# Feed-forward of a transformer block: magnitudes for FP4 rounding from ScalarE, the rounding constant in one VectorE operation, the first turn of z behind group 27

## The chip, the core and the metric

The kernel runs on one core of a Trainium2 chip. The metric is the time of one execution on the device in microseconds. The core's engines work side by side, each through its own queue in order: TensorE (PE; its weight loads are shown as PEld), VectorE (DVE), ScalarE (ACT), GpSimd (POOL) and the queue that issues transfers (SP). They wait for each other by semaphores that are written out by hand.

## The reference

The block takes x of shape (4, 2048, 256) in fp32. Feed-forward quantises activations and weights to FP4 in blocks of 16 and multiplies the dequantised values.

```
def fp4_quant_dequant(x):            # blocks of 16 along the last axis
    scale = max(max|xb| / 6, 1e-12)
    xn = xb / scale
    idx = searchsorted(_MID, |xn|)   # grid 0, .5, 1, 1.5, 2, 3, 4, 6
    return _GRID[idx] * sign(xn) * scale
def fp4_linear(x, w): return einsum(quant(x), quant(w))
def ffn(x):                          # 256 -> 704 -> 256
    h = silu(fp4_linear(x, w_gate)) * fp4_linear(x, w_up)
    return fp4_linear(h, w_down)
x = x + 0.5 * ffn(layernorm(x), ...)
x = x + attention(layernorm(x), ...)     # 16 heads of 16
x = x + 0.5 * ffn(layernorm(x), ...)     # the same weights
```

## The kernel before

The program runs in stages: weights, first feed-forward (tag f1), projection, attention, and the merge (output projection added to x) that leads into the second feed-forward (f2). x stays in SBUF as 64 tiles of 128 rows by 256. The change touches `ffn_phase`, which both feed-forward stages use, and one constant of `Merge`.

Feed-forward is a software pipeline over the tiles. Each engine has a function `step(i, q, live)` that issues its part of several tiles; `live(k)` says whether tile i + k exists, and q = i % 2 picks the buffer. Per tile the work is:

- ScalarE normalises x to z (L469). VectorE makes the block scale of z: maxima (L508), scale (L513), its inverse (L516). These three are called the z chain here. GpSimd multiplies z by the inverse, which gives zs (L589).
- zs is rounded to the FP4 grid by adding and subtracting a constant that depends on each element's exponent. VectorE makes that constant from zs: the exponent by a bitwise and (L546), then max with 1 and times 1.5 * 2^22 (L552). GpSimd adds it (L575, called zr), subtracts it (L577) and multiplies by the scale (L581, zq).
- TensorE turns zq (L641), ScalarE copies the turn out (L463), TensorE multiplies by the gate and up weights (L656), ScalarE takes silu (L475), VectorE multiplies by up (L519, h).
- VectorE makes the block scale of h (L527, L535, and the inverse L538), scales h (L541, called hs), makes its constant (L549, L555) and adds it (L558, the sum). GpSimd subtracts it (L586, hr) and multiplies by the scale (L594, hq). TensorE turns hq (L613) and multiplies by the down weights (L624, L630); VectorE adds to x (L523) and, in the first stage, takes statistics (L530).

In one step i VectorE works on z of tile i + 3, h of tile i and x of tile i - 4. The order on its queue is z chain, h, x, scale of h, hs, then the constants of z and h in turns, then the sum. The first product of a tile waits for h of the tile before, since both use the same PSUM banks.

In the merge, VectorE adds 32 groups of two tiles to x while TensorE projects them, up to six groups ahead; `STEP_AFTER` puts feed-forward steps -4 to -1 behind groups 12, 15, 18 and 21. TensorE's part of step -1 is the turn of z of tile 0.

Of the kernel before, what the change touches and what calls it, by code (L numbers as in the profile page):

```python
# [22 lines left out]
ALU = mybir.AluOpType  # L23
ACT = mybir.ActivationFunctionType
# [3 lines left out]
I32 = mybir.dt.int32  # L28

P = 128  # L30
D = 256
I = 704
# [14 lines left out]
EXPONENT = 0x7F800000  # L47

ROUNDER = 1.5 * 2.0**22

# [339 lines left out]
def ffn_phase(nc, m, tag, out, lead=None, tail=None):  # L392

    with ExitStack() as ctx:
        def sb(name, shape, dt=F32):
            return ctx.enter_context(nc.sbuf_tensor(f"{name}_{tag}", shape, dt))

        def sem(name):
            return ctx.enter_context(nc.semaphore(f"{name}_{tag}"))
# [5 lines left out]
        z, zs = (sb(n, [P, 2, D]) for n in ("z", "z_scaled"))  # L405
        spare = m.va[:, 7 * S:]
        zq = spare[:, 0:2 * D].rearrange("p (a d) -> p a d", a=2)
        zM, zr = (sb(n, [P, D]) for n in ("z_rounder", "z_rounded"))
        small = spare[:, 2 * D + 2 * I:]
        zamax = small[:, 0:XB]  # L410
        zscale, zinv = (small[:, (1 + 2 * k) * XB:(3 + 2 * k) * XB].rearrange("p (a b) -> p a b", a=2) for k in range(2))
# [1 line left out]
        silu = sb("silu", [P, I])  # L413
        h, hr = (sb(n, [P, I]) for n in ("h", "h_rounded"))
        hs = sb("h_scaled", [P, 2, I])
        hM = sb("h_rounder", [P, 2, I]) if out is None else m.factor[:, 0:2 * I].rearrange("p (a i) -> p a i", a=2)
        hq = spare[:, 2 * D:2 * D + 2 * I]
        hamax, hinv = small[:, 5 * XB:5 * XB + HB], sb("h_inv", [P, HB])
        hscale = sb("h_scale", [P, 2, HB])
# [5 lines left out]
        ps_dn = bank("ps_dn", [P, 2, 512])  # L425

        z_ready, z_step, z_scaled = sem("z_ready"), sem("z_step"), sem("z_scaled_ready")
        m_step, pool_z = sem("m_step"), sem("pool_z_step")
        zT_turned, zT_kept = sem("zT_turned"), sem("zT_kept")
        gu_done, silu_done, h_step, hr_ready, hq_ready = (sem(n) for n in ("gu_done", "silu_done", "h_step", "hr_ready", "hq_ready"))  # L430
        hT_turned, hT_kept, main_done, dn_done, x_done = (sem(n) for n in ("hT_turned", "hT_kept", "dn_main_done", "dn_done", "x_done"))
# [1 line left out]
        stored = sem("stored")  # L433
        AHEAD, TURN, DOWN, UPDATE = 4, 2, 3, 4
        Z_STEPS = 3
        M_STEPS = 2
        PZ_STEPS = 3
        H_STEPS = 8
        gate = ps_gu[:, 0:2, 0:HW]
        up = ps_gu[:, 2:4, 0:HW]  # L440

# [13 lines left out]
        with nc.Block() as block:  # L455
            @block.scalar
            def _(act):
                def step(i, q, live):
                    if live(1):
                        act.wait_ge(zT_turned, i + 2)  # L460
                        if live(-1):
                            act.wait_ge(gu_done, i)
                        nc.scalar.copy(zT[:, 1 - q, :], ps_zT).then_inc(zT_kept, 1)  # L463
                    if live(4):
                        if lead is not None:
                            lead.wait_norm(act, i + 4)
                        if live(2):
                            act.wait_ge(z_scaled, i + 3)
                        nc.scalar.activation(z[:, q, :], m.x[:, i + 4, :], ACT.Identity,  # L469
                                             bias=m.shift[:, bass.ds(i + 4, 1)], scale=m.rstd[:, bass.ds(i + 4, 1)]).then_inc(z_ready, 1)  # L470
                    if live(0):
                        act.wait_ge(gu_done, i + 1)
                        if live(-1):
                            act.wait_ge(h_step, (i - 1) * H_STEPS + 1)
                        nc.scalar.activation(halves(silu[:]), gate, ACT.Silu, scale=1.0 / SHRINK).then_inc(silu_done, 1)  # L475
                    if live(-TURN):
                        act.wait_ge(hT_turned, i - TURN + 1)
                        t = i - TURN
                        if live(-TURN - 2):
                            act.wait_ge(dn_done if t % 2 else main_done, t - 1 if t % 2 else t // 2)  # L480
                        c = chunks(t)
                        nc.scalar.copy(hT[:, c[0] * P:(c[-1] + 1) * P], ps_hT[:, 0:len(c) * P]).then_inc(hT_kept, 1)

                if lead is None:
                    for i in range(-AHEAD, 0):
                        at(step, i)
                else:
                    lead.scalar(act, lambda i: at(step, i))
                for i in range(NT + UPDATE):
                    at(step, i)  # L490
                    if tail is not None:
                        tail.scalar(act, i)

            @block.vector
            def _(dve):
                def step(i, q, live):
# [5 lines left out]
                    def link(k):  # L502

                        dve.wait_ge(h_step, i * H_STEPS + k)

# [8 lines left out]
                    if z3:  # L514
                        dve.wait_ge(z_step, (i + 3) * Z_STEPS + 2)
                        nc.vector.reciprocal(zinv[:, 1 - q, :], zscale[:, 1 - q, :]).then_inc(z_step, 1)  # L516
                    if here:
                        dve.wait_ge(silu_done, i + 1)
                        nc.vector.tensor_tensor(halves(h[:]), up, halves(silu[:]), ALU.mult).then_inc(h_step, 1)  # L519
# [19 lines left out]
                    if here:  # L539
                        link(4)  # L540
                        nc.vector.tensor_tensor(blocks_of(hs[:, q, :]), blocks_of(h[:]), spread(hinv[:], I), ALU.mult).then_inc(h_step, 1)  # L541
                    if z3:
                        dve.wait_ge(z_scaled, i + 4)
                        if live(2):
                            dve.wait_ge(pool_z, (i + 2) * PZ_STEPS + 2)
                        nc.vector.tensor_scalar(zM[:].bitcast(I32), zs[:, 1 - q, :].bitcast(I32), EXPONENT, None, ALU.bitwise_and).then_inc(m_step, 1)  # L546
                    if here:
                        link(5)
                        nc.vector.tensor_scalar(hM[:, q, :].bitcast(I32), hs[:, q, :].bitcast(I32), EXPONENT, None, ALU.bitwise_and).then_inc(h_step, 1)  # L549
                    if z3:  # L550
                        dve.wait_ge(m_step, (i + 3) * M_STEPS + 1)
                        nc.vector.tensor_scalar(zM[:], zM[:], 1.0, ROUNDER, ALU.max, ALU.mult).then_inc(m_step, 1)  # L552
                    if here:
                        link(6)
                        nc.vector.tensor_scalar(hM[:, q, :], hM[:, q, :], 1.0, ROUNDER, ALU.max, ALU.mult).then_inc(h_step, 1)  # L555
                    if here:
                        link(7)
                        nc.vector.tensor_tensor(hs[:, q, :], hs[:, q, :], hM[:, q, :], ALU.add).then_inc(h_step, 1)  # L558

                if lead is None:  # L560
                    for i in range(-AHEAD, 0):
                        at(step, i)
# [7 lines left out]
            @block.gpsimd  # L570
            def _(pool):
                def step(i, q, live):
                    if live(3):
                        pool.wait_ge(m_step, (i + 4) * M_STEPS)
                        nc.gpsimd.tensor_tensor(zr[:], zs[:, 1 - q, :], zM[:], ALU.add).then_inc(pool_z, 1)  # L575
                        pool.wait_ge(pool_z, (i + 3) * PZ_STEPS + 1)
                        nc.gpsimd.tensor_tensor(zr[:], zr[:], zM[:], ALU.subtract).then_inc(pool_z, 1)  # L577
                        pool.wait_ge(pool_z, (i + 3) * PZ_STEPS + 2)
                        if live(1):
                            pool.wait_ge(zT_turned, i + 2)  # L580
                        nc.gpsimd.tensor_tensor(blocks_of(zq[:, 1 - q, :]), blocks_of(zr[:]), spread(zscale[:, 1 - q, :], D), ALU.mult).then_inc(pool_z, 1)  # L581
                    if live(0):
                        pool.wait_ge(h_step, (i + 1) * H_STEPS)
                        if live(-1):
                            pool.wait_ge(hq_ready, i)
                        nc.gpsimd.tensor_tensor(hr[:], hs[:, q, :], hM[:, q, :], ALU.subtract).then_inc(hr_ready, 1)  # L586
                    if live(4):
                        pool.wait_ge(z_step, (i + 5) * Z_STEPS)
                        nc.gpsimd.tensor_tensor(blocks_of(zs[:, q, :]), blocks_of(z[:, q, :]), spread(zinv[:, q, :], D), ALU.mult).then_inc(z_scaled, 1)  # L589
                    if live(0):  # L590
                        pool.wait_ge(hr_ready, i + 1)
                        if live(-2):
                            pool.wait_ge(hT_turned, i - q)
                        nc.gpsimd.tensor_tensor(blocks_of(hq[:, q * I:(q + 1) * I]), blocks_of(hr[:]), spread(hscale[:, q, :], I), ALU.mult).then_inc(hq_ready, 1)  # L594

                if lead is None:
                    for i in range(-AHEAD, 0):
                        at(step, i)
                else:
                    lead.gpsimd(pool, lambda i: at(step, i))  # L600
                for i in range(NT + UPDATE):
                    at(step, i)
# [616 lines left out]
class Merge:  # L1219
# [5 lines left out]
    LASTG = B * H // GROUP - 1  # L1225
    NORM_AFTER = PER_BATCH - 1
    STEP_AFTER = {12: -4, 15: -3, 18: -2, 21: -1}

    def __init__(self, nc, m, norm, ctx):
        self.nc, self.m, self.norm = nc, m, norm  # L1230
# [30 lines left out]
    def tensor(self, pe, step):  # L1261
        nc, m = self.nc, self.m
        for i in range(self.NG):
# [8 lines left out]
                    last = nc.tensor.matmul(self.bank(i)[:, t, :], m.group(b * KD + k)[:, tile * P:(tile + 1) * P],  # L1272
                                            m.w_outT[:, k, :], start=(k == 0), stop=(k == KD - 1))
            last.then_inc(self.y_done, 1)
            if self.STEP_AFTER.get(i) == -1:
                step(-1)

    def scalar(self, act, step):
# [104 lines left out]
```

## Time and profile before

| What | Value |
|---|---|
| Median of 3 runs | 4094.99 us (4093.78 to 4096.86) |
| Profiled execution, its own time | 4097.73 us |
| Its span, first to last instruction | 4096.0 us |
| TensorE busy | 3990.7 us, 97% |
| VectorE busy | 3760.6 us, 92% |
| ScalarE busy | 2443.8 us, 60% |
| GpSimd busy | 1017.6 us, 25% |
| Granted TensorE clock, mean | 0.991 |

Busy shares are means over stages that differ: feed-forward takes some 540 us at each end of the run, attention most of the middle. Rows of a timeline give start and length of an instruction in us; an instruction that stands blocked counts as running, so a long row can be work or a wait inside it.

### The profile page before, as it was taken

The page shows a single profiled execution, that of the slowest core. Times are in us where ns is not written, and L with a number is a line of the kernel's source. Part 1 is how long each engine was busy: PE and PEld are TensorE (multiplying, and loading weights), DVE is VectorE, ACT ScalarE, POOL GpSimd, SP SyncE. Part 2 cuts the span into 40 slices and gives each one's busy share as a digit, 9 for nine tenths or more (in the row PEclk, how much of TensorE's full clock was granted, in tenths as well). Part 3 has the DMA queues.
Part 4 walks back from the last instruction along what each step waited for, and adds up shares of the span by engine and source line. Part 5 has one row for each costly group of instructions (what it writes and reads, how often), then busy time and mean ns, then how long its engine had stood idle before and what let it go on. Part 6 is the DMA issues. An engine that isn't in the chain of part 4 may idle for free. (4 is left out here: it accounts for less than half of the span.)

```text
span 4096.0 us, 108789 instructions
## 1 busy us (share of the span) xinstructions
PE 3990.7 (97%) x46221; PEld 2262.9 (55%) x46221; DVE 3760.6 (92%) x6366; ACT 2443.8 (60%) x2778; POOL 1017.6 (25%) x1154
## 2 busy tenths in 40 slices
PE   3999999999999999999999999999999999899999
PEld 2777765547864444444444444444444444677776
DVE  7999994699999999999999999999999996799998
ACT  2222225477777777777777777777777778222222
POOL 3777763300000000000000000000000000277776
PEclk7999999999999999999999999999999999999999
DMA  3000003310010011011101001011000100100000
GB/s 142 1 1 1 1 1 116 118 55 22 26 36 21 29 31 29 21 30 32 27 23 35 26 21 41 21 30 31 29 22 26 35 22 12 41 11 21 16 16 21
DMA packets 77790, 126.96 MB, mean 31 GB/s; under 512 B 27704, under 2 KB 56824, under 8 KB 75512
## 3 DMA queue, kind: packets, MB, share of 16 engines
q1 hardware_dynamic: 77304, 119.99, 9.9%
q8 instruction: 364, 5.96, 0.6%
q14 instruction: 122, 1.00, 0.1%
HBM read 73.20 MB, written 36.96 MB: 27 GB/s over the span
## 5 line engine op out<-in xcount | busy, mean ns | idle before, releaser
L1120 DVE TENSOR_REDUCE stats<-ps_b 128x1 f32<-128x512 f32 x4016 | 2487.3, 682 | 102.0 <-PE ps_b L1169 1.7
L1107 ACT ACTIVATE probs<-ps_s 128x1024 f32<-128x1024 f32 x2048 | 1983.7, 1022 | 650.5 <-PE ps_s L1203 650.5
L1169 PE MATMUL ps_b<-w_ffn 96*32 96x512 bf16 x10688 | 1099.4, 381 | 3.2 <-PEq L785 2.9
L1181 PE MATMUL ps_o<-probs,w_qkvT 128*32 128x512 f32 x8192 | 1081.3, 592 | 0.6 <-ACT probs L1107 0.6
L1203 PE MATMUL ps_s<-w_ffn 99*32 99x512 bf16 x10752 | 969.2, 380 | 0.5 <-ACT probs L1107 0.5
L656 PE MATMUL ps_gu_f<-w_ffn,zT_f 128*128 128x352 f32 x2048 | 641.2, 467 | 14.2 <-DVE h_f L519 9.5
L1203 PEld LDWEIGHTS ps_s<-w_ffn 99*32 99x32 bf16 x10752 | 348.2, 98 | 385.4 <-issue 201.7
L1169 PEld LDWEIGHTS ps_b<-w_ffn 96*32 96x32 bf16 x10688 | 345.2, 96 | 378.1 <-issue 181.2
L1169 PE MATMUL ps_b<-K,Q 96*32 96x512 bf16 x5376 | 551.1, 381 | 0.2
L1203 PE MATMUL ps_s<-Q,K 99*32 99x512 bf16 x5632 | 505.8, 381 | 2.1 <-ACT probs L1107 2.1
L656 PEld LDWEIGHTS ps_gu_f<-w_ffn,zT_f 128*128 128x128 f32 x2048 | 383.8, 192 | 217.9 <-issue 13.0
L717 POOL TENSOR_TENSOR w_ffn<-w_ffn 128x16 bf16<-128x16 f32 x64 | 14.1, 221 | 1802.4 <-DVE w_ffn L1126 1794.1
L1181 PEld LDWEIGHTS ps_o<-probs,w_qkvT 128*32 128x32 f32 x8192 | 293.5, 111 | 169.2 <-ACT probs L1107 1.6
L475 ACT ACTIVATE silu_f<-ps_gu_f 128x704 f32<-128x704 f32 x128 | 97.0, 758 | 382.0 <-PE ps_gu_f L656 376.6
L1203 PEld LDWEIGHTS ps_s<-Q,K 99*32 99x32 bf16 x5632 | 182.2, 98 | 209.9 <-issue 102.8
L1169 PEld LDWEIGHTS ps_b<-K,Q 96*32 96x32 bf16 x5376 | 170.7, 96 | 190.6 <-issue 89.4
L541 DVE TENSOR_TENSOR h_scaled_f<-h_f,h_inv_f 128x704 f32<-128x704 f32 x128 | 227.6, 1778 | 4.4
L463 ACT COPY zT_f<-ps_T_f 128x256 f32<-128x256 f32 x128 | 47.8, 374 | 255.7 <-PE ps_T_f L641 255.7
L1067 POOL COPY w_qkvT<-v_then_heads 128x256 f32<-128x256 f32 x64 | 25.4, 397 | 699.4 <-PE ps_o L1181 699.4
L594 POOL TENSOR_TENSOR v_then_heads<-h_rounded_f,h_scale_f 128x704 f32<-128x704 f32 x128 | 177.6, 1387 | 0.6
L575 POOL TENSOR_TENSOR z_rounded_f<-z_scaled_f,z_rounder_f 128x256 f32<-128x256 f32 x128 | 119.2, 931 | 224.4 <-DVE z_rounder_f L552 224.4
L577 POOL TENSOR_TENSOR z_rounded_f<-z_rounded_f,z_rounder_f 128x256 f32<-128x256 f32 x128 | 157.7, 1232 | 10.0
(157 smaller groups left out, 3365.9 us busy)
## 6 DMA issues: line engine op xcount, KB each, us to landing
w_ffn<-qk_parts_dram SPq DMA_DIRECT2D x84, 192.0 KB
w_ffn<-qk_parts_dram SPq DMA_DIRECT2D x84, 128.0 KB
x_res<-in_L_attn_x SPq DMA_DIRECT2D x4, 2048.0 KB, 20.4
qk_parts_dram<-factor SPq DMA_DIRECT2D x32, 256.0 KB, 2.9
qk_parts_dram<-w_ffn SPq DMA_DIRECT2D x32, 256.0 KB, 3.2
qk_parts_dram<-first_group SPq DMA_DIRECT2D x32, 256.0 KB, 2.5
factor<-denom_dram SPq DMA_DIRECT2D x64, 128.0 KB, 5.0
out<-x_res SPq DMA_DIRECT2D x16, 512.0 KB, 2.6
```

What stands on the lines that cost most here:

```text
L463: nc.scalar.copy(zT[:, 1 - q, :], ps_zT).then_inc(zT_kept, 1)
L475: nc.scalar.activation(halves(silu[:]), gate, ACT.Silu, scale=1.0 / SHRINK).then_inc(silu_done, 1)
L541: nc.vector.tensor_tensor(blocks_of(hs[:, q, :]), blocks_of(h[:]), spread(hinv[:], I), ALU.mult).then_inc(h_step, 1)
L575: nc.gpsimd.tensor_tensor(zr[:], zs[:, 1 - q, :], zM[:], ALU.add).then_inc(pool_z, 1)
L577: nc.gpsimd.tensor_tensor(zr[:], zr[:], zM[:], ALU.subtract).then_inc(pool_z, 1)
L594: nc.gpsimd.tensor_tensor(blocks_of(hq[:, q * I:(q + 1) * I]), blocks_of(hr[:]), spread(hscale[:, q, :], I), ALU.mult).then_inc(hq_ready, 1)
L656: last = nc.tensor.matmul(ps_gu[:, c, 0:HW], zT[:, q, k * P:(k + 1) * P], m.w_guT[:, k, c * HW:(c + 1) * HW], start=(k == 0), stop=(k == K ...
L1107: nc.scalar.activation(probs[:, (2 * kt + half) % 4, :], ps_s[:, half, :], ACT.Exp, scale=float(DH) ** -0.5).then_inc(exped, 1)
L1120: nc.vector.tensor_reduce(mx[:, s, k // 4, bass.ds(k % 4, 1)], ps_b[:, bank, :], AX.X, ALU.max).then_inc(bank_free, 1)
L1169: last = nc.tensor.matmul(ps_b[j:j + STRIP, bank, :], Q[s][0:PAIRS, qt * P + j:qt * P + j + STRIP], K[s][0:PAIRS, kb * 512:(kb + 1) * 512] ...
L1181: last = nc.tensor.matmul(ps_o[32 * c:32 * c + 32, :], V[s][:, kt, :], probs[:, (2 * kt + c // 2) % 4, (c % 2) * 512:(c % 2 + 1) * 512], s ...
L1203: last = nc.tensor.matmul(ps_s[j:j + STRIP, half, (c % 2) * 512:(c % 2 + 1) * 512], K[s][:, kt * P + j:kt * P + j + STRIP], Q[s][:, c * 51 ...
```

## The change

It has four parts. ScalarE makes the magnitudes of zs and hs (`z_abs`, `h_abs`). VectorE then makes each constant in one operation, max(|v|, 1.5) * 2^22, in the place of bitwise and, max and multiply; the element's full magnitude stands where its exponent stood, and the grid that results is still the one of the reference. VectorE's constants and the sum move from the end of step i to behind the z chain of step i + 1, ahead of h. In the merge, TensorE's turn of z of tile 0 moves from behind group 21 to behind group 27.

```diff
+FLOOR, UNIT = 1.5, 2.0**22
...
-        zM, zr = (sb(n, [P, D]) for n in ("z_rounder", "z_rounded"))
+        zA, zr = (sb(n, [P, D]) for n in ("z_abs", "z_rounded"))
...
# scalar, behind z's normalising and ahead of silu
+                    if live(2):
+                        act.wait_ge(z_scaled, i + 3)
+                        if live(1):
+                            act.wait_ge(pool_z, (i + 1) * PZ_STEPS + 2)
+                        nc.scalar.activation(zA[:], zs[:, q, :], ACT.Abs).then_inc(z_abs, 1)
+                    if live(-1):
+                        act.wait_ge(h_step, (i - 1) * H_STEPS + 5)
+                        nc.scalar.activation(hA[:, 1 - q, :], hs[:, 1 - q, :], ACT.Abs).then_inc(h_abs, 1)
...
# vector, behind the z chain and ahead of h
+                    if live(2):
+                        dve.wait_ge(z_abs, i + 3)
+                        nc.vector.tensor_scalar(zA[:], zA[:], FLOOR, UNIT, ALU.max, ALU.mult).then_inc(z_rounder, 1)
+                    if live(-1):
+                        dve.wait_ge(h_abs, i)
+                        nc.vector.tensor_scalar(hA[:, 1 - q, :], hA[:, 1 - q, :], FLOOR, UNIT, ALU.max, ALU.mult).then_inc(h_step, 1)
+                        dve.wait_ge(h_step, (i - 1) * H_STEPS + 6)
+                        nc.vector.tensor_tensor(hs[:, 1 - q, :], hs[:, 1 - q, :], hA[:, 1 - q, :], ALU.add).then_inc(h_step, 1)
...
# vector, at the end of the step
-                    if z3:
-                        dve.wait_ge(z_scaled, i + 4)
-                        if live(2):
-                            dve.wait_ge(pool_z, (i + 2) * PZ_STEPS + 2)
-                        nc.vector.tensor_scalar(zM[:].bitcast(I32), zs[:, 1 - q, :].bitcast(I32), EXPONENT, None, ALU.bitwise_and).then_inc(m_step, 1)
-                    if here:
-                        link(5)
-                        nc.vector.tensor_scalar(hM[:, q, :].bitcast(I32), hs[:, q, :].bitcast(I32), EXPONENT, None, ALU.bitwise_and).then_inc(h_step, 1)
-                    if z3:
-                        dve.wait_ge(m_step, (i + 3) * M_STEPS + 1)
-                        nc.vector.tensor_scalar(zM[:], zM[:], 1.0, ROUNDER, ALU.max, ALU.mult).then_inc(m_step, 1)
-                    if here:
-                        link(6)
-                        nc.vector.tensor_scalar(hM[:, q, :], hM[:, q, :], 1.0, ROUNDER, ALU.max, ALU.mult).then_inc(h_step, 1)
-                    if here:
-                        link(7)
-                        nc.vector.tensor_tensor(hs[:, q, :], hs[:, q, :], hM[:, q, :], ALU.add).then_inc(h_step, 1)
...
# gpsimd: zr waits for z's one operation
-                        pool.wait_ge(m_step, (i + 4) * M_STEPS)
+                        pool.wait_ge(z_rounder, i + 4)
...
# merge
+    TURN_AFTER = 27
...
-            if self.STEP_AFTER.get(i) == -1:
+            if i == self.TURN_AFTER:
                 step(-1)
```

VectorE's queue in the first feed-forward, from hs of one tile to h of the next. Before:

```order
L541 TENSOR_TENSOR h_scaled_f<-h_f,h_inv_f 128x704
L546 TENSOR_SCALAR z_rounder_f<-z_scaled_f 128x256
L549 TENSOR_SCALAR h_rounder_f<-h_scaled_f 128x704
L552 TENSOR_SCALAR z_rounder_f<-z_rounder_f 128x256
L555 TENSOR_SCALAR h_rounder_f<-h_rounder_f 128x704
L558 TENSOR_TENSOR h_scaled_f<-h_scaled_f,h_rounder_f 128x704
L508 TENSOR_REDUCE v_then_heads<-z_f 128x16
L513 TENSOR_SCALAR v_then_heads<-v_then_heads 128x16
L516 RECIPROCAL v_then_heads<-v_then_heads 128x16
L519 TENSOR_TENSOR h_f<-ps_gu_f,silu_f 128x704
```

The same stretch of VectorE's queue with the change (line numbers of the changed kernel: L559 is hs, L518 to L526 the z chain, L529 and L532 the constants, L534 the sum, L537 h; behind h stand L541 x, L545 and L553 the scale of h):

```order
L559 TENSOR_TENSOR h_scaled_f<-h_f,h_inv_f 128x704
L518 TENSOR_REDUCE v_then_heads<-z_f 128x16
L523 TENSOR_SCALAR v_then_heads<-v_then_heads 128x16
L526 RECIPROCAL v_then_heads<-v_then_heads 128x16
L529 TENSOR_SCALAR z_abs_f<-z_abs_f 128x256
L532 TENSOR_SCALAR h_abs_f<-h_abs_f 128x704
L534 TENSOR_TENSOR h_scaled_f<-h_scaled_f,h_abs_f 128x704
L537 TENSOR_TENSOR h_f<-ps_gu_f,silu_f 128x704
```

Two instructions are gone, and the z chain stands ahead of the constants and the sum instead of behind them.

ScalarE's queue for one tile of the first feed-forward, with what each row waits for. Before:

```order
L463 COPY zT_f<-ps_T_f 128x256 [waits gu_done_f1,zT_turned_f1]
L469 ACTIVATE z_f<-x_res,shift,rstd 128x256 [waits z_scaled_ready_f1]
L475 ACTIVATE silu_f<-ps_gu_f 128x704 [waits h_step_f1,gu_done_f1]
L482 COPY hT_f<-ps_T_f 128x768 [waits dn_done_f1,hT_turned_f1]
```

The same tile on ScalarE with the change:

```order
L465 COPY zT_f<-ps_T_f 128x256 [waits gu_done_f1,zT_turned_f1]
L471 ACTIVATE z_f<-x_res,shift,rstd 128x256 [waits z_scaled_ready_f1]
L477 ACTIVATE z_abs_f<-z_scaled_f 128x256 [waits pool_z_step_f1,z_scaled_ready_f1]
L480 ACTIVATE h_abs_f<-h_scaled_f 128x704 [waits h_step_f1]
L485 ACTIVATE silu_f<-ps_gu_f 128x704 [waits h_step_f1,gu_done_f1]
L492 COPY hT_f<-ps_T_f 128x768 [waits dn_done_f1,hT_turned_f1]
```

Both magnitudes come in between z's normalising and silu; no load of another function table appears among these rows. GpSimd's queue keeps its order, with other names of operands and semaphores.

## Rows read from the trace of the kernel before

**Rows 1.** Busy times in two stretches of steady feed-forward (window, length; per engine busy, instructions; clock).
```profile
110.00:570.00 460.00, 460.00 (x1991) 327.40 (x1990) 450.32 (x841) 132.82 (x224) 357.77 (x337) 1.00 0.00 1
3590.00:4050.00 460.00, 460.00 (x1991) 327.50 (x1990) 448.37 (x786) 132.85 (x224) 357.79 (x338) 1.00 0.04 16
```

**Rows 2.** Timeline, PE: gate/up products, first stage tiles 3, 61; second stage 60, 61, 62.
```profile
101.32 4.97 PE L656 MATMUL ps_gu_f<-w_ffn,zT_f 128*128 128x352 f32 x16
...
577.65 4.90 PE L656 MATMUL ps_gu_f<-w_ffn,zT_f 128*128 128x352 f32 x16
...
4048.20 4.97 PE L656 MATMUL ps_gu_f<-w_ffn,zT_f 128*128 128x352 f32 x16
...
4056.76 4.90 PE L656 MATMUL ps_gu_f<-w_ffn,zT_f 128*128 128x352 f32 x16
...
4064.53 4.90 PE L656 MATMUL ps_gu_f<-w_ffn,zT_f 128*128 128x352 f32 x16
```

**Rows 3.** Timeline, first feed-forward, one steady tile: start, length, engine, line, instruction.
```profile
308.70 1.55 DVE L541 TENSOR_TENSOR h_scaled_f<-h_f,h_inv_f 128x704 f32<-128x704 f32 x1
...
310.18 0.28 DVE L546 TENSOR_SCALAR z_rounder_f<-z_scaled_f 128x256 int32<-128x256 int32 x1
...
310.82 0.28 DVE L552 TENSOR_SCALAR z_rounder_f<-z_rounder_f 128x256 f32<-128x256 f32 x1
...
311.02 0.52 DVE L555 TENSOR_SCALAR h_rounder_f<-h_rounder_f 128x704 f32<-128x704 f32 x1
311.18 0.94 POOL L575 TENSOR_TENSOR z_rounded_f<-z_scaled_f,z_rounder_f 128x256 f32<-128x256 f32 x1 [1.67 <-DVE z_rounder_f L552]
...
311.57 1.30 DVE L558 TENSOR_TENSOR h_scaled_f<-h_scaled_f,h_rounder_f 128x704 f32<-128x704 f32 x1
...
313.52 0.25 DVE L516 RECIPROCAL v_then_heads<-v_then_heads 128x16 f32<-128x16 f32 x1
...
313.69 0.83 DVE L519 TENSOR_TENSOR h_f<-ps_gu_f,silu_f 128x704 f32<-128x704 f32 x1
...
314.11 1.69 POOL L586 TENSOR_TENSOR h_rounded_f<-h_scaled_f,h_rounder_f 128x704 f32<-128x704 f32 x1
...
315.89 0.54 DVE L535 TENSOR_SCALAR h_scale_f<-v_then_heads 128x44 f32<-128x44 f32 x1
316.33 1.40 POOL L594 TENSOR_TENSOR v_then_heads<-h_rounded_f,h_scale_f 128x704 f32<-128x704 f32 x1
```

**Rows 4.** Line L541 over the whole run: duration ns min/median/max.
```profile
L541 DVE TENSOR_TENSOR h_scaled_f<-h_f,h_inv_f x128: 891/1556/2133, 86.1 to 4081.3; 128x704 f32<-128x704 f32 x128
```

**Rows 5.** Timeline, second feed-forward, tile 4: VectorE and GpSimd around L535.
```profile
3588.14 1.68 POOL L586 TENSOR_TENSOR h_rounded_f<-h_scaled_f,factor 128x704 f32<-128x704 f32 x1
...
3589.50 0.36 DVE L535 TENSOR_SCALAR h_scale_f<-v_then_heads 128x44 f32<-128x44 f32 x1
3589.77 0.62 POOL L589 TENSOR_TENSOR z_scaled_f<-z_f,v_then_heads 128x256 f32<-128x256 f32 x1
...
3590.35 1.39 POOL L594 TENSOR_TENSOR v_then_heads<-h_rounded_f,h_scale_f 128x704 f32<-128x704 f32 x1
3590.35 2.13 DVE L541 TENSOR_TENSOR h_scaled_f<-h_f,h_inv_f 128x704 f32<-128x704 f32 x1
```

**Rows 6.** Timeline, first steps, GpSimd idle: first and last of the z chain.
```profile
67.99 0.42 DVE L508 TENSOR_REDUCE v_then_heads<-z_f 128x16 f32<-128x256 f32 x1 [0.93 <-ACT z_f L469]
...
68.65 0.25 DVE L516 RECIPROCAL v_then_heads<-v_then_heads 128x16 f32<-128x16 f32 x1
```

**Rows 7.** Groups by line, ScalarE, SBUF to SBUF (xcount | busy us, mean ns).
```profile
L814 ACT CAST w_ffn<-qk_rest 128x2048 bf16<-128x2048 f32 x8 | 15.2, 1902 | 2.4 <-DVE qk_rest L911 2.4
...
L799 ACT CAST first_group<-qk_rest 128x1024 bf16<-128x1024 f32 x2 | 2.1, 1045 | 2.6 <-DVE qk_rest L911 2.6
```

**Rows 8.** Timeline, merge, VectorE: start of step -2, and the next group.
```profile
3530.91 0.40 DVE L508 TENSOR_REDUCE v_then_heads<-z_f 128x16 f32<-128x256 f32 x1
...
3533.08 0.68 DVE L1290 TENSOR_TENSOR x_res<-ps_dn_f,x_res 128x512 f32<-128x512 f32 x1
```

More of the change, by code:

```diff
@@ L415, in ffn_phase @@
         hs = sb("h_scaled", [P, 2, I])
-        hM = sb("h_rounder", [P, 2, I]) if out is None else m.factor[:, 0:2 * I].rearrange("p (a i) -> p a i", a=2)
+        hA = sb("h_abs", [P, 2, I]) if out is None else m.factor[:, 0:2 * I].rearrange("p (a i) -> p a i", a=2)
         hq = spare[:, 2 * D:2 * D + 2 * I]
@@ L427, in ffn_phase @@
         z_ready, z_step, z_scaled = sem("z_ready"), sem("z_step"), sem("z_scaled_ready")
-        m_step, pool_z = sem("m_step"), sem("pool_z_step")
+        z_abs, h_abs, z_rounder, pool_z = (sem(n) for n in ("z_abs_ready", "h_abs_ready", "z_rounder_ready", "pool_z_step"))
         zT_turned, zT_kept = sem("zT_turned"), sem("zT_kept")
@@ L435, in ffn_phase @@
         Z_STEPS = 3
-        M_STEPS = 2
         PZ_STEPS = 3
-        H_STEPS = 8
+        H_STEPS = 7
         gate = ps_gu[:, 0:2, 0:HW]
@@ L573, in step @@
                     if live(3):
-                        pool.wait_ge(m_step, (i + 4) * M_STEPS)
-                        nc.gpsimd.tensor_tensor(zr[:], zs[:, 1 - q, :], zM[:], ALU.add).then_inc(pool_z, 1)
+                        pool.wait_ge(z_rounder, i + 4)
+                        nc.gpsimd.tensor_tensor(zr[:], zs[:, 1 - q, :], zA[:], ALU.add).then_inc(pool_z, 1)
                         pool.wait_ge(pool_z, (i + 3) * PZ_STEPS + 1)
-                        nc.gpsimd.tensor_tensor(zr[:], zr[:], zM[:], ALU.subtract).then_inc(pool_z, 1)
+                        nc.gpsimd.tensor_tensor(zr[:], zr[:], zA[:], ALU.subtract).then_inc(pool_z, 1)
                         pool.wait_ge(pool_z, (i + 3) * PZ_STEPS + 2)
@@ L585, in step @@
                             pool.wait_ge(hq_ready, i)
-                        nc.gpsimd.tensor_tensor(hr[:], hs[:, q, :], hM[:, q, :], ALU.subtract).then_inc(hr_ready, 1)
+                        nc.gpsimd.tensor_tensor(hr[:], hs[:, q, :], hA[:, q, :], ALU.subtract).then_inc(hr_ready, 1)
                     if live(4):
```

## Prediction

> **What bounds the kernel now.** I read the windows first. In 460 us of either feed-forward stage TensorE is busy throughout, VectorE 450.32 us and GpSimd 357.77 us [rows 1]. Ends of matmuls are modelled, so a full TensorE says little, and both stages issue the same 1991 of its instructions in that time: they run at the same pace. That pace comes from the starts of the gate/up products: tiles 3 to 61 of the first stage take 577.65 - 101.32 = 476.33 us, 8.21 per tile [rows 2]. TensorE's own need is visible at the end of the second stage: the long step 60 to 61 takes 8.56, and the short step 61 to 62, for which z is finished and VectorE has less to do, takes 7.77 [rows 2]. A pair is 16.33 then and 16.43 in steady state. So TensorE waits only 0.05 us per tile, and could give back at most 2 stages x 58 tiles x 0.05 = 5.8 us. It is a close second bound, not the first.
>
> The first bound shows in the timeline of one tile, VectorE and GpSimd read together [rows 3]. L555 ends at 311.54, and L575, issued earlier, ends 0.58 behind it, at 312.12. L558, issued at 311.57, ends 0.75 behind L575, at 312.87. L541 takes 0.89 us at best and 2.13 at worst for one shape [rows 4], and ends 0.74 behind hq, issued in the same hundredth (92.48 against 91.74) [rows 5]. These VectorE instructions and GpSimd's take turns. The reader is to see one chain through both engines: hs ends 310.25; rounding constants until 311.54 (1.29); zr until 312.12 (0.58); the sum L558 until 312.87 (0.75); L577 and zq until hr starts at 314.11 (1.24); hr and zs until hq starts at 316.33 (2.22); hq until 317.73 (1.40); the next hs 0.74 later. The sum is 8.22, the whole period.
>
> **The change, part by part.** *Rounding constants.* L546, L549, L552, L555 go; one operation for z and one for h stay (the same kind and shapes as L552 and L555). VectorE loses one 0.28 and one 0.52 us instruction per tile, together 0.64, the distance from the start of L546 to that of L552 [rows 3]. Were VectorE's total the bound, 0.64 a tile would be the gain; the chain decides instead. *Order.* The new step has L518, L523, L526 (the z chain), then the two constants, then the sum. Before, the z chain ran behind the sum, while GpSimd worked on L577 and zq, and cost the chain nothing. Now GpSimd has finished hq when hs ends and can do nothing before zr, and zr waits for z's constant, behind the z chain. From the end of hs to the end of h's constant:
> - before 1.29 [rows 3];
> - after: the first instruction starts 0.07 before hs ends, as L546 does; the z chain from its first to its last start takes 0.66 when GpSimd is idle [rows 6]; the next instruction starts 0.17 later, as L519 behind L516; h's constant 0.20 later, as L555 behind L552; it takes 0.52 [rows 3]. -0.07 + 0.66 + 0.17 + 0.20 + 0.52 = 1.48.
>
> Everything behind it (zr, sum, L577, zq, hr, zs, hq) keeps order and operands. So the chain grows by 0.19 us per tile.
>
> *Does hs still wait for hq?* The z chain no longer stands between the sum and h, so VectorE reaches L535 (now L553) about 0.8 us earlier against the sum: L519 to L535 is 2.20 [rows 3], and 312.80 + 2.20 = 315.00, while hr ends at 315.80. So it will stand behind hr, as it does in [rows 5]: hr ends at 3589.82, L535 at 3589.86, zs at 3590.39, and hs and hq are issued together at 3590.35. There hq went first and hs took 2.13. I found four such tiles, two at the start of each stage, and hq won all four; in the second stage's steady tiles hs also loses. I take it that hs keeps losing, so the last 0.74 stays. The Trainium skill ("SBUF — State Buffer", Who interferes with whom) says that VectorE and GpSimd share a port pair under an exclusive lock and that issue order decides who blocks; the trace agrees with the lock (0.74 behind hq), and by the page a few hundredths more for VectorE would turn the order, which is rival A.
>
> *Magnitudes on ScalarE.* It is busy 132.82 of 460 us. Its SBUF-to-SBUF copies take 1.045 for 1024 and 1.902 for 2048 columns [rows 7], so 0.84 ns a column and 0.19 fixed: an estimate of 0.78 for 704 and 0.40 for 256 columns. h's magnitude starts when hs ends and is there 0.78 plus two handovers of about 0.04 later, 0.86; VectorE wants it at -0.07 + 0.66 + 0.17 + 0.20 = 0.96. z's magnitude is made from a tile scaled a step before. So both cost nothing, covered by the z chain; the cover is 0.10 us thin. Bounds: nothing, and rival B. What now stands behind a late magnitude on ScalarE is silu, and h waits for silu; but TensorE needs 8.17 of a longer period, so its product, and silu with it, comes no later against h than now.
>
> *GpSimd and TensorE.* Only operand names and semaphores change; h now ends at 312.80 + 0.83 = 313.63 on the clock of [rows 3], zq still near 314.11, so the turn of z, which stands ahead of the product on TensorE's queue, becomes what TensorE waits for. That wait lies inside the longer period and costs nothing of its own.
>
> *Merge and ends.* In the merge VectorE is what the product of tile 0 waits for. Step -2 costs it 2.17 now, with the wait for zs [rows 8]. Step -3 shrinks to the z chain (0.66 + 0.20 = 0.86, saves 1.3), step -2 to 1.06 (saves 1.1). Step -1 needs the magnitude of tile 1, which on ScalarE stands behind the copy of the first turn, now behind group 27: between a gain of 1.1 and a loss of the step's length, 2.2; I take a loss of 0.6, about the middle. Merge: -1.8. The first tiles of each stage need two magnitudes in series in place of an instruction of 0.28; +0.7 per stage, bounds 0 and 1.5. The last tile of each stage has h's magnitude (0.78 and handovers) in place of a 0.52 instruction: +0.3 each. All ends: -1.8 + 1.4 + 0.6 = +0.2, bounds -3 and +4.
>
> **Sum.** 58 tiles x 2 stages x 0.19 = 22.0; with the ends 22.2. The profiled execution took 4097.73 us, its span 4096.00 and 1.73 around it, so 4119.9; it was 2.74 above the median of the runs shown, 4094.99. Against that median I predict 4117.2, so 4117 us, 0.5% slower. What a measurement here can tell from no change is about 0.2%, 8.2 us.
>
> **Rivals.**
> A. *hs gets in ahead of hq.* Then hq overlaps the z chain, the shared chain falls below 8.2, and TensorE's 8.17 per tile is left: -5.8 and the ends +0.2, 4089. For it: the two are issued within 0.01 us. Against it: four of four in exactly this place, in both stages. It decides if L553 ends some hundredths sooner behind hr. This is the other side, and even it stays within 0.2%, since TensorE's floor caps any gain; to be faster by over 8.2 us the merge would have to add its full 3.5 (1.3 + 1.1 + 1.1) at no cost elsewhere.
> B. *h's magnitude comes late.* With twice the fixed part that the copies show (0.38 in place of 0.19) it takes 0.97 and is there at 1.05: h's constant moves by 0.1; beyond 1.12 (z's constant 0.28 long from 0.76, and a handover) zr goes first and the constant, L577 and the sum reorder, some 0.15 more than the main case. 0.10 to 0.15 x 116 = 12 to 17 us on top: 4129 to 4134.
> C. *The change does nothing to the pace*, because another wait already holds 8.21 and the added 0.19 disappears in it: ends alone, 4095. For it speaks only the tight match of TensorE and VectorE; against it, that the chain sums to the period without slack.
>
> **Chances and range.** Main case 0.72 (own range 4111 to 4123), A 0.10, B 0.12, C 0.06. The range 4104 to 4136 takes in main, B and the bounds of the ends, and leaves out A and C, 0.16. Faster by over 0.2%: 0.03 (part of A, with the merge at its best); same: 0.14 (the rest of A, C, a little of main); slower: 0.83.
>
> **What would show it.** Right: gate/up starts 8.40 apart on average in both stages; the new hs (L559) at 2.1 us in both, first stage too, where L541 took 1.55; L553 stretched to about 0.8; GpSimd idle before L575 longer than 1.67 by 0.2; h's constant with no wait on ScalarE. Wrong: an hs of about 0.9 to 1.5 with hq behind it (A), idle time before L532 put down to ScalarE (B), an unchanged 8.21 (C), or a first product of the second stage that does not start about 2 us earlier against the merge's first group (my merge term).

## The result, and the profile after the change

The changed kernel takes 4115.43 us (median of 5 runs, 4114.33 to 4117.43) against 4094.99 for the kernel before, run beside it: ratio 1.0049, 95% interval 1.0038 to 1.006. It is 0.5% slower. The profiled execution has a span of 4113.6 us against 4096.0.

The two stretches of steady feed-forward, which answer to [rows 1]:

```profile
110.00:570.00 460.00, 455.37 (x1962) 319.97 (x1961) 450.45 (x718) 191.48 (x332) 352.37 (x333) 1.00 0.00 1
3590.00:4050.00 460.00, 454.26 (x1957) 319.33 (x1958) 448.34 (x662) 192.02 (x333) 352.32 (x333) 1.00 0.04 16
```

TensorE issues 1962 and 1957 instructions in 460 us in place of 1991, and is no longer busy throughout. VectorE is busy as long as before (450.45 us) with 718 instructions in place of 841: the instructions that left took their own time with them, and what stayed stands longer. The starts of the gate/up products of tiles 3 and 61 answer to [rows 2]:

```profile
101.04 4.90 PE L656 MATMUL ps_gu_f<-w_ffn,zT_f 128*128 128x352 f32 x16
...
584.04 4.90 PE L656 MATMUL ps_gu_f<-w_ffn,zT_f 128*128 128x352 f32 x16
```

They are 483.00 us apart, 8.33 per tile in place of 8.21. One tile of the first stage, which answers to [rows 3]:

```profile
311.00 2.13 DVE L559 TENSOR_TENSOR h_scaled_f<-h_f,h_inv_f 128x704 f32<-128x704 f32 x1
...
313.06 0.41 DVE L518 TENSOR_REDUCE v_then_heads<-z_f 128x16 f32<-128x256 f32 x1
313.17 0.79 ACT L480 ACTIVATE h_abs_f<-h_scaled_f 128x704 f32<-128x704 f32 x1 [1.19 <-DVE h_scaled_f L559]
313.50 0.17 DVE L523 TENSOR_SCALAR v_then_heads<-v_then_heads 128x16 f32<-128x16 f32 x1
...
313.71 0.25 DVE L526 RECIPROCAL v_then_heads<-v_then_heads 128x16 f32<-128x16 f32 x1
313.88 0.23 DVE L529 TENSOR_SCALAR z_abs_f<-z_abs_f 128x256 f32<-128x256 f32 x1
314.02 0.51 DVE L532 TENSOR_SCALAR h_abs_f<-h_abs_f 128x704 f32<-128x704 f32 x1
...
314.19 0.93 POOL L575 TENSOR_TENSOR z_rounded_f<-z_scaled_f,z_abs_f 128x256 f32<-128x256 f32 x1 [1.80 <-DVE z_abs_f L529]
...
314.57 1.30 DVE L534 TENSOR_TENSOR h_scaled_f<-h_scaled_f,h_abs_f 128x704 f32<-128x704 f32 x1
...
317.12 1.67 POOL L586 TENSOR_TENSOR h_rounded_f<-h_scaled_f,h_abs_f 128x704 f32<-128x704 f32 x1
...
318.05 0.78 DVE L553 TENSOR_SCALAR h_scale_f<-v_then_heads 128x44 f32<-128x44 f32 x1
...
319.33 2.13 DVE L559 TENSOR_TENSOR h_scaled_f<-h_f,h_inv_f 128x704 f32<-128x704 f32 x1
319.33 1.38 POOL L594 TENSOR_TENSOR v_then_heads<-h_rounded_f,h_scale_f 128x704 f32<-128x704 f32 x1
```

From the end of hs (313.13) to the end of h's constant (314.53) there are now 1.40 us, before 1.29. Then come zr (ends 0.59 later), the sum (0.75), the two further operations of z (hr starts 1.25 later), hr and zs (2.21), hq (1.38) and the rest of hs behind it (0.75): 8.33, the period, with no slack in it. L553 waits for hr (0.78 here, 1.00 in the second stage), hs and hq are issued in the same hundredth, and hs takes 2.13. It does so in all steady tiles, as its group shows (xcount | busy, mean ns | idle before); GpSimd's idle time before zr is in the group of L575, 99.0 us in 55 tiles, 1.80 each in place of 1.67:

```profile
L559 DVE TENSOR_TENSOR h_scaled_f<-h_f,h_inv_f 128x704 f32<-128x704 f32 x56 | 119.3, 2131 | 1.9
L575 POOL TENSOR_TENSOR z_rounded_f<-z_scaled_f,z_abs_f 128x256 f32<-128x256 f32 x55 | 51.3, 932 | 99.0 <-DVE z_abs_f L529 99.0
L532 DVE TENSOR_SCALAR h_abs_f<-h_abs_f 128x704 f32<-128x704 f32 x55 | 28.2, 513 | 0.0
```

h's constant, L532, has no idle time before it.

In the merge (VectorE, ScalarE and TensorE from step -3 to the second stage's first product) things went the other way than I forecast. It answers to [rows 8]. The first two rows are of the kernel before, its third addition of the merge and its first product of the second stage; the others are of the changed kernel, from the same addition on:

```profile
3502.22 0.67 DVE L1290 TENSOR_TENSOR x_res<-ps_gu_f,x_res 128x512 f32<-128x512 f32 x1
...
3552.62 7.96 PE L656 MATMUL ps_gu_f<-w_ffn,zT_f 128*128 128x352 f32 x16 [4.18 <-DVE x_res L1290]
```

```profile
3509.74 0.68 DVE L1291 TENSOR_TENSOR x_res<-ps_gu_f,x_res 128x512 f32<-128x512 f32 x1
...
3532.12 0.40 DVE L518 TENSOR_REDUCE v_then_heads<-z_f 128x16 f32<-128x256 f32 x1
...
3532.93 0.63 DVE L1291 TENSOR_TENSOR x_res<-ps_gu_f,x_res 128x512 f32<-128x512 f32 x1
...
3537.03 0.40 DVE L518 TENSOR_REDUCE v_then_heads<-z_f 128x16 f32<-128x256 f32 x1
...
3537.98 0.68 DVE L1291 TENSOR_TENSOR x_res<-ps_dn_f,x_res 128x512 f32<-128x512 f32 x1
...
3542.77 0.25 DVE L526 RECIPROCAL v_then_heads<-v_then_heads 128x16 f32<-128x16 f32 x1
...
3548.67 0.38 PE L641 MATMUL ps_T_f<-ident,v_then_heads 128*128 128x128 f32 x2
3549.09 0.37 ACT L465 COPY zT_f<-ps_T_f 128x256 f32<-128x256 f32 x1 [14.37 <-PE ps_T_f L641]
...
3549.86 0.40 ACT L477 ACTIVATE z_abs_f<-z_scaled_f 128x256 f32<-128x256 f32 x1
3550.30 0.29 DVE L529 TENSOR_SCALAR z_abs_f<-z_abs_f 128x256 f32<-128x256 f32 x1 [7.28 <-ACT z_abs_f L477]
...
3551.24 3.72 PE L1273 MATMUL ps_gu_f<-w_outT,v_then_heads 128*128 128x256 f32 x16 [2.19 <-DVE x_res L1291]
...
3563.73 2.68 PE L656 MATMUL ps_gu_f<-w_ffn,zT_f 128*128 128x352 f32 x4 [5.32 <-DVE x_res L1291]
```

Steps -3 and -2 did shrink, to 0.81 and 0.95. But step -1 stands 7.28 us before L529: z's magnitude of tile 1 is behind the copy of the first turn on ScalarE, and that turn is behind group 27 on TensorE, which had only just got there. Then TensorE, out of free banks, waits 2.19 for VectorE.

The difference of the spans, 17.69 us, by stretches of the two traces: tiles 3 to 61 of the first stage +6.67 and of the second +6.69; from the merge's third addition to the second stage's first product +3.60 (50.40 before, 54.00 after); all the rest +0.73.

### The profile page after: what moved, and what is told of

It reads as the page before. It is cut to its first block and busy times, and to the rows that moved or that the text cites. A ratio compares the mean times of both kernels' runs of the same rounds, so it can differ in the third digit from the quotient of the medians.

```text
span 4113.6 us, 108789 instructions
## 1 busy us (share of the span) xinstructions
PE 3993.2 (97%) x46221; PEld 2535.7 (62%) x46221; DVE 3763.4 (91%) x6110; ACT 2584.6 (63%) x3034; POOL 1016.0 (25%) x1154
## 5 line engine op out<-in xcount | busy, mean ns | idle before, releaser
L1169 PE MATMUL ps_b<-w_ffn 96*32 96x512 bf16 x10688 | 1158.3, 381 | 3.2 <-PEq L785 2.9
L1203 PE MATMUL ps_s<-w_ffn 99*32 99x512 bf16 x10752 | 1011.5, 380 | 0.5 <-ACT probs L1107 0.5
L1203 PEld LDWEIGHTS ps_s<-w_ffn 99*32 99x32 bf16 x10752 | 440.2, 98 | 303.7 <-issue 173.2
L1169 PEld LDWEIGHTS ps_b<-w_ffn 96*32 96x32 bf16 x10688 | 424.3, 96 | 307.5 <-issue 163.0
L1181 PEld LDWEIGHTS ps_o<-probs,w_qkvT 128*32 128x32 f32 x8192 | 351.5, 111 | 117.3 <-ACT probs L1107 1.5
L1203 PEld LDWEIGHTS ps_s<-Q,K 99*32 99x32 bf16 x5632 | 220.5, 98 | 175.8 <-issue 91.1
L1169 PEld LDWEIGHTS ps_b<-K,Q 96*32 96x32 bf16 x5376 | 217.3, 96 | 149.7 <-issue 77.2
L559 DVE TENSOR_TENSOR h_scaled_f<-h_f,h_inv_f 128x704 f32<-128x704 f32 x128 | 261.8, 2045 | 4.4
L575 POOL TENSOR_TENSOR z_rounded_f<-z_scaled_f,z_abs_f 128x256 f32<-128x256 f32 x128 | 117.7, 920 | 264.4 <-DVE z_abs_f L529 264.4
L471 ACT ACTIVATE z_f<-x_res,shift,rstd 128x256 f32<-128x256 f32 x128 | 76.6, 600 | 164.5 <-POOL z_scaled_f L589 161.0
L577 POOL TENSOR_TENSOR z_rounded_f<-z_rounded_f,z_abs_f 128x256 f32<-128x256 f32 x128 | 157.2, 1228 | 10.0
```

The costliest lines, as they stand in the source:

```text
L575: nc.gpsimd.tensor_tensor(zr[:], zs[:, 1 - q, :], zA[:], ALU.add).then_inc(pool_z, 1)
L577: nc.gpsimd.tensor_tensor(zr[:], zr[:], zA[:], ALU.subtract).then_inc(pool_z, 1)
L1169: last = nc.tensor.matmul(ps_b[j:j + STRIP, bank, :], Q[s][0:PAIRS, qt * P + j:qt * P + j + STRIP], K[s][0:PAIRS, kb * 512:(kb + 1) * 512] ...
L1181: last = nc.tensor.matmul(ps_o[32 * c:32 * c + 32, :], V[s][:, kt, :], probs[:, (2 * kt + c // 2) % 4, (c % 2) * 512:(c % 2 + 1) * 512], s ...
L1203: last = nc.tensor.matmul(ps_s[j:j + STRIP, half, (c % 2) * 512:(c % 2 + 1) * 512], K[s][:, kt * P + j:kt * P + j + STRIP], Q[s][:, c * 51 ...
```

## The experiments

Each time stands beside runs of the kernel before on the same chip: 4095.44 us median for the order alone, the magnitudes alone, z's constant first and the changed kernel with the turn behind group 21; 4095.66 for the other four. Periods are means over the starts of h's product from tile 10 to tile 60 in the first stage's trace: 8.21 before, 8.33 after the change.

**The order alone.** The kernel before, its four VectorE operations and its turn kept, with constants and sum moved behind the z chain of the next step:

```diff
 z chain of tile i+3
+zM and, hM and, zM max/mult, hM max/mult, sum   (tiles i+2, i-1)
 h, x, hamax, bn_stats, hscale, hinv, hs
-zM and, hM and, zM max/mult, hM max/mult, sum   (tiles i+3, i)
```

> The kernel before, with its own four VectorE operations for the constants and its turn behind group 21, but constants and sum moved behind the z chain of the next step, as the change orders them. Theory O: the stretch from the end of hs to the end of h's constant grows from 1.29 by the z chain, 0.66 + 0.17 - 0.07 + 0.07 = 0.83, so the period goes from 8.21 to about 9.0 and the time by 116 x 0.83 = 96 to about 4190. Rival S (order is free, ScalarE's magnitudes cost): 4095, unchanged.

Measured: 4184.14 us, ratio 1.0218 (1.0204 to 1.0232); period 8.96. One tile, start and length:

```profile
310.35 2.13 DVE L557 TENSOR_TENSOR h_scaled_f<-h_f,h_inv_f 128x704 f32<-128x704 f32 x1
...
312.41 0.40 DVE L508 TENSOR_REDUCE v_then_heads<-z_f 128x16 f32<-128x256 f32 x1
...
314.00 0.52 DVE L530 TENSOR_SCALAR h_rounder_f<-h_rounder_f 128x704 f32<-128x704 f32 x1
...
314.17 0.94 POOL L573 TENSOR_TENSOR z_rounded_f<-z_scaled_f,z_rounder_f 128x256 f32<-128x256 f32 x1 [2.43 <-DVE z_rounder_f L527]
```

hs ends at 312.48, h's constant at 314.52: 2.04 in place of 1.29, and 0.75 is what the period grew by. The order costs what it adds between hs and the constants, with no ScalarE in it. (My 0.83 took the pitch from z's to h's first operation as 0.20; with the z chain ahead it is 0.14 here too.)

**The magnitudes alone.** The changed kernel with the order of before:

```diff
+z's constant, h's constant, sum
 z chain
-z's constant, h's constant, sum
```

> The changed kernel with the order of before on VectorE: both constants and the sum ahead of the z chain, magnitudes still from ScalarE. Theory O: z's constant starts as hs ends, the chain falls below TensorE's 8.17, the time is about 4097 as with z's constant alone moved; h's constant now waits for ScalarE (about 0.8 us behind hs), which shows as idle time of VectorE but not in the period. Rival S: the wait for h's magnitude sets the pace, the period stays 8.3, time 4115 or above.

Measured: 4097.26, ratio 1.0001 (0.9992 to 1.001); period 8.20. The time is as expected, but not the way to it: TensorE's 8.13 is not reached.

```profile
313.29 1.39 POOL L594 TENSOR_TENSOR v_then_heads<-h_rounded_f,h_scale_f 128x704 f32<-128x704 f32 x1
313.58 1.15 DVE L553 TENSOR_SCALAR h_scale_f<-v_then_heads 128x44 f32<-128x44 f32 x1
...
315.22 0.89 DVE L559 TENSOR_TENSOR h_scaled_f<-h_f,h_inv_f 128x704 f32<-128x704 f32 x1
316.03 0.28 DVE L518 TENSOR_SCALAR z_abs_f<-z_abs_f 128x256 f32<-128x256 f32 x1
...
316.97 0.54 DVE L521 TENSOR_SCALAR h_abs_f<-h_abs_f 128x704 f32<-128x704 f32 x1 [0.65 <-ACT h_abs_f L480]
...
321.50 1.39 POOL L594 TENSOR_TENSOR v_then_heads<-h_rounded_f,h_scale_f 128x704 f32<-128x704 f32 x1
```

VectorE reaches L553 when hq already runs, and L553 stands behind it (1.15); hs itself is then free (0.89). Later VectorE waits 0.65 for h's magnitude. Four operations became two and the pace is that of before: what the removed ones saved went into the wait for ScalarE and into L553. Both are links of one chain that has no slack: hq starts at 313.29, L553 ends 1.44 later, then hs (1.38), h's magnitude (0.82), h's constant (0.58), GpSimd's L577, with which it takes turns (0.58), and the sum (0.75); hr starts 0.44 later and the next hq 2.22 after that, at 321.50. That is 8.21, the period. How far the pace would fall without one of the two was not tried.

**z's constant first.** The changed kernel with one instruction moved:

```diff
+nc.vector.tensor_scalar(zA[:], zA[:], FLOOR, UNIT, ALU.max, ALU.mult)
 nc.vector.tensor_reduce(zamax[:], ...); zscale; zinv
-nc.vector.tensor_scalar(zA[:], zA[:], FLOOR, UNIT, ALU.max, ALU.mult)
 hA's tensor_scalar; sum
```

> The changed kernel with z's constant moved ahead of the z chain of VectorE (order: z's constant, z chain, h's constant, sum), ScalarE untouched. Theory O (the order costs: zr waits for z's constant behind the z chain while GpSimd is idle): the idle time before zr falls from 1.80 to about 1.0, the chain through VectorE and GpSimd falls to about 7.8 to 8.1, TensorE's 8.17 sets the pace, and 116 tiles x 0.16 = 18 us come back: about 4097. Rival S (the magnitudes on ScalarE cost: h's constant can't start sooner whatever the order): period stays 8.33, time 4115. In between, if h's constant loses a turn against GpSimd's second pass over z: 4105.

Measured: 4092.09, ratio 0.9991 (0.9982 to 1.0); period 8.13. One tile:

```profile
312.99 0.28 DVE L518 TENSOR_SCALAR z_abs_f<-z_abs_f 128x256 f32<-128x256 f32 x1
...
313.35 0.73 POOL L575 TENSOR_TENSOR z_rounded_f<-z_scaled_f,z_abs_f 128x256 f32<-128x256 f32 x1 [1.03 <-DVE z_abs_f L518]
...
314.16 0.73 POOL L577 TENSOR_TENSOR z_rounded_f<-z_rounded_f,z_abs_f 128x256 f32<-128x256 f32 x1
...
314.32 0.95 DVE L532 TENSOR_SCALAR h_abs_f<-h_abs_f 128x704 f32<-128x704 f32 x1
```

zr starts 0.36 after z's constant, with GpSimd idle for 1.03 in this tile, 1.71 in the next, 1.28 on average. h's constant does lose a turn to L577 (0.95 in place of 0.51), and it does not matter any more: TensorE sets the pace. That it is busy for all of 460 us is no proof of it, as the kernel before shows the same at 8.21; but it issues 2011 instructions in that time in place of 1991, and VectorE's h now stands idle for silu, which waits for TensorE's product, in 17 of 57 tiles, where it did so in none before.

```profile
110.00:570.00 460.00, 460.00 (x2011) 329.60 (x2011) 443.36 (x738) 190.13 (x339) 330.79 (x341) 1.00 0.00 1
```

23 us came back by the medians (the merge of this run is no better: 55.07 from its third addition to the first product, and a wait of 7.80 for z's magnitude).

**hs ahead of hq.** My rival A needed L559 to be issued a little ahead of hq. zs in two instructions of 128 columns delays hq by that much:

```diff
-nc.gpsimd.tensor_tensor(zs[:, q, :], z[:, q, :], spread(zinv), mult)
+nc.gpsimd.tensor_tensor(zs[:, q, 0:128], z[:, q, 0:128], spread(zinv), mult)
+nc.gpsimd.tensor_tensor(zs[:, q, 128:256], z[:, q, 128:256], spread(zinv), mult)
```

> The changed kernel with zs on GpSimd in two instructions of 128 columns in place of one of 256, so that hq is issued about 0.1 to 0.2 us later and hs stands ready before it. If the order of issue decides who goes first, hs takes 0.9 in place of 2.13, hq runs beside the z chain, and the chain falls to about TensorE's 8.11: 4091 to 4097. If hq goes first whatever the order, zs is only longer: 8.33 + 0.1 to 0.2 per tile, 4127 to 4139.

Measured: 4093.22, ratio 0.9992 (0.9983 to 1.0001); period 8.13. One tile:

```profile
312.68 0.93 DVE L559 TENSOR_TENSOR h_scaled_f<-h_f,h_inv_f 128x704 f32<-128x704 f32 x1
312.82 2.03 POOL L595 TENSOR_TENSOR v_then_heads<-h_rounded_f,h_scale_f 128x704 f32<-128x704 f32 x1
```

hs, issued 0.14 ahead, takes 0.93, and hq takes 2.03 in place of 1.39. The Trainium skill ("SBUF — State Buffer", Who interferes with whom) says that the order of issue decides who blocks; this trace agrees, 0.14 us one way against a tie that GpSimd won the other way. In 68 of the 114 steady tiles (110 to 570 us and 3590 to 4050 us) hs is issued 0.09 to 0.15 ahead and takes 0.89 to 0.93; in the other 46 hq is issued 0.22 to 0.59 ahead and hs takes 1.55 to 1.92. The order of issue decides in both directions; why the tiles differ was not followed up. It is enough for the chain to fall below TensorE: h waits for silu in 44 of 57 tiles of the first stage. So a longer instruction on GpSimd made the kernel 22 us faster than the changed one.

**How thin the cover of h's magnitude is.** h's magnitude in two instructions of 352 columns:

```diff
-nc.scalar.activation(hA[:, 1 - q, :], hs[:, 1 - q, :], ACT.Abs)
+nc.scalar.activation(hA[:, 1 - q, 0:HW], hs[:, 1 - q, 0:HW], ACT.Abs)
+nc.scalar.activation(hA[:, 1 - q, HW:I], hs[:, 1 - q, HW:I], ACT.Abs)
```

> The changed kernel with h's magnitude on ScalarE in two instructions of 352 columns in place of one of 704. Together they end about 0.09 us later (one of 256 columns takes 0.40, one of 704 0.79). In the changed kernel h's magnitude ends 0.06 before h's constant starts, so by my theory of the chain it just makes it: the constant starts 0.07 to 0.09 later, the period is 8.41, the time 4125. Rival (there is slack between h's magnitude and the constant): 4115, unchanged.

Measured: 4125.57, ratio 1.0069 (1.0055 to 1.0082); period 8.40. Two rows of one tile:

```profile
316.10 0.48 ACT L481 ACTIVATE h_abs_f<-h_scaled_f 128x352 f32<-128x352 f32 x1
...
316.40 0.23 DVE L530 TENSOR_SCALAR z_abs_f<-z_abs_f 128x256 f32<-128x256 f32 x1
316.61 0.53 DVE L533 TENSOR_SCALAR h_abs_f<-h_abs_f 128x704 f32<-128x704 f32 x1
```

h's constant starts 0.21 behind z's in place of 0.14, and the period is 0.08 longer. ScalarE's last 0.09 us all but reached the path: the cover in the changed kernel is about 0.02, the 0.09 less 0.07.

**The turn.** Three kernels: the changed one with the turn back behind group 21; the one before with its turn behind group 27; z's constant first with the turn behind group 23.

```diff
 changed kernel:                -TURN_AFTER = 27   +TURN_AFTER = 21
 kernel before:                 -step(-1) on TensorE behind group 21   +behind group 27
 z's constant first:            -TURN_AFTER = 27   +TURN_AFTER = 23
```

> The changed kernel with the first turn of z back behind group 21. Theory M (in the merge VectorE waited 7.28 us in step -1 for ScalarE's magnitude of tile 1, because ScalarE's queue held it behind the copy of the turn behind group 27): that wait goes; TensorE instead waits about 2 us for zq of tile 0, and its ten groups after that set the end, so the first product of the second stage comes about 4 us earlier and the time is about 4111. Rival (the loss lies in the longer series of ScalarE magnitudes, not in the place of the turn): 4115, unchanged. The steady tiles keep 8.33 in either case.

Measured: 4107.75, ratio 1.0031 (1.0019 to 1.0043); period 8.33 as in the changed kernel. In the merge:

```profile
3541.27 0.44 PE L641 MATMUL ps_T_f<-ident,v_then_heads 128*128 128x128 f32 x2 [1.94 <-POOL v_then_heads L581]
...
3541.54 5.31 PE L1273 MATMUL ps_gu_f<-w_outT,v_then_heads 128*128 128x256 f32 x16
...
3543.77 0.23 DVE L529 TENSOR_SCALAR z_abs_f<-z_abs_f 128x256 f32<-128x256 f32 x1
```

TensorE waits 1.94 for zq, and VectorE finds z's magnitude there. From the merge's third addition to the second stage's first product this trace takes 50.95 us: 3.05 of the 3.60 are back. Behind TensorE's wait TensorE's granted clock stood at 0.5 (1.2 in place of 2.4 GHz) from 3542.6 to 3546.0, and the group there took 5.31 in place of the 3.62 of most groups. VectorE waits for TensorE from there on, so up to 1.7 of the 50.95 belong to the clock; the traces of the kernel before and of the changed one show no such fall inside the merge until the last microsecond ahead of the first product. The medians differ by 7.7; the two kernels were not run side by side, and the intervals of their ratios leave some 1 to 14 us for it, so the size is that of the traces.

> The kernel before with only the first turn of z moved behind group 27. Theory M (the late turn costs only because VectorE waits for a ScalarE magnitude that stands behind its copy): the kernel before takes no magnitude from ScalarE, so nothing waits, 4095, unchanged. Rival (a turn behind group 27 delays TensorE's first products by itself): 3 to 5 us more, 4099.

Measured: 4096.73, ratio 1.0 (0.9991 to 1.0009); 50.40 from the third addition to the first product, as before. The late turn by itself costs nothing. It costs where something on VectorE's path hangs behind it.

> The changed kernel with z's constant ahead of the z chain and the turn behind group 23 in place of 27. Theory M: the wait of VectorE in step -1 shrinks from 7.3 to about 0.5 us, TensorE finds zq ready and doesn't wait; 5 us come back against the run with z's constant first alone (4092): 4087. Rival: no change, 4092.

Measured: 4081.91, ratio 0.9964 (0.9951 to 0.9978): 0.36% faster than the kernel before, and 0.8% than the changed one. Its merge:

```profile
3528.27 0.38 PE L641 MATMUL ps_T_f<-ident,v_then_heads 128*128 128x128 f32 x2
...
3529.89 0.29 DVE L518 TENSOR_SCALAR z_abs_f<-z_abs_f 128x256 f32<-128x256 f32 x1 [0.88 <-ACT z_abs_f L477]
...
3544.40 6.67 PE L656 MATMUL ps_gu_f<-w_ffn,zT_f 128*128 128x352 f32 x16 [1.93 <-DVE x_res L1291]
```

Here zq is ready when TensorE comes to the turn, VectorE waits 0.88 for the magnitude, and 48.15 us lie between the third addition and the first product: 6.9 less than in the same order with the turn behind group 27, and 2.25 less than before.

## Why the prediction was right, and where it was off

The forecast was 4117 and the time is 4115.4. The mechanism held; of the terms, one was too large and one had the wrong sign.

**The chain, and the order as its cost.** Right. The order alone costs 89 us with four operations; ScalarE's magnitudes in the old order leave the pace at 8.20; z's constant moved ahead takes the loss away. The pace is read from alternating turns of VectorE and GpSimd, and the experiments on the order moved it by the time that they added or took between hs and the sum, until TensorE took over.

**The 0.19 per tile** was mis-sized: it measured 0.115 (8.33 against 8.21 from the same two rows), so 13.4 us in place of 22.0. The stretch from hs to the end of h's constant came to 1.40 and not 1.48, since the pitch from z's constant to h's is 0.14, not the 0.20 that I carried over from two operations with another instruction pattern around them; the other links of the chain are the same within 0.02.

**hs keeps losing to hq.** Right: 2.13 in both stages, the first one too. But the tie was as fragile as rival A said: 0.14 us the other way, in 68 of 114 tiles, is worth the whole loss.

**Magnitudes cost nothing, covered by the z chain.** Right for time in this order; in the old one, where no z chain covers it, the wait for h's magnitude is a link of the chain. They take 0.79 and 0.40 us (forecast 0.78 and 0.40). The cover of 0.10 was about 0.02: rival B was closer than its 0.12 chance looked, and 0.09 us more on ScalarE cost 10 us.

**The merge, -1.8 forecast, +3.6 measured.** The step that failed is "step -1 ... between a gain of 1.1 and a loss of the step's length, 2.2". The bound was wrong. I took the step's length for the longest possible wait, but the magnitude waits for a place in TensorE's queue, six groups further on, and the wait was 7.28. VectorE can't take the additions behind L529 meanwhile, so the banks fill and TensorE stops too. With z's constant first and the turn behind group 23, where TensorE does not wait and VectorE only 0.88, the merge is 2.25 us shorter than before; I had forecast 1.8 with the turn behind group 27.

**TensorE's own need** is not the 8.165 that I read from the last steps: three kernels with different work on VectorE and GpSimd (z's constant first with either turn, zs in two) all come to 8.13, and in all three VectorE's h waits for silu in some tiles. The room below the kernel before was 0.08 per tile and 9 us, not 0.05 and 5.8.

**First tiles and ends.** The +0.7 for each stage's first tiles is not to be seen. The first stage's end is 1.4 longer in this trace from h's product of tile 61 to the projection's first turn (32.92 against 31.50), but 31.28 in the run with the turn at 21, which has the same instructions there; so that isn't the change. It is the clock: it was granted at 0.5 from 617.7 to 621.1 in the changed kernel's trace, behind an idle time of 1.40 on TensorE, and the last products L624 and L630 took 1.10 and 3.67 in place of 0.70 and 2.43. The +0.3 for each stage's last tile doesn't show in that stretch either.

The steady tiles took 8.6 us less than forecast, the merge 5.4 more, the rest 1.3 less (0.73 against 2.0): 22.2 became 17.7 between the profiled executions. The misses partly cancel, and the total is nearer than its terms.

## What to carry to other kernels

Where two engines take turns on one resource, count the chain through both, and ask of each instruction not how long it is but whether the other engine is idle while it runs: the z chain costs nothing behind the sum, and 0.75 us a tile ahead of the constants (the order alone). Removing instructions from a busy engine gains nothing if the order that comes with it lets its partner idle; put first what the partner waits for. When work moves to a third engine, look at what stands ahead of it in that engine's queue at the phase changes too, and bound the wait by that queue, not by the length of the step that waits.

## What the runs showed of the hardware

- One VectorE instruction of 44 columns (L553) took 0.16 us at best and 1.15 in the first stage's steady tiles of the magnitudes alone, where it started 0.29 behind hq and ended 0.05 behind its end. A tiny instruction pays for all that is left of the one that it meets.
- An instruction cut in two on GpSimd (0.40 + 0.40 in place of 0.62) made the kernel 22 us faster than the changed one, by some 0.14 us of lead for VectorE in 68 of 114 steady tiles.
- ScalarE's magnitudes of 704 and 256 columns, 0.79 and 0.40 us, did not grow by more than 0.02 when VectorE and GpSimd were blocking each other: z's ran beside the blocked hs in all 56 steady tiles of the changed kernel's first stage and took 0.40. The Trainium skill ("SBUF — State Buffer", Who interferes with whom) says that ScalarE never waits on anyone; these traces agree.
